# Cross attentions: one reciprocal for each half of a step's row sums, the first one behind the maxima

## The chip, the cores and the metric

The kernel runs on one core of one Trainium2 chip. The metric is the device time of one execution in microseconds (us), the median of several. The core's engines are PE (TensorE, matrix products and transposes; PEld is its weight load), DVE (VectorE), ACT (ScalarE), POOL (GpSimd) and SP (which issues the DMAs). Each runs its own queue in order; they wait for each other on semaphores. Matmuls write PSUM, in eight banks of 2 KB per partition; POOL works on SBUF.

## The reference, cut to what matters

The program is a Perceiver block of two layers over 16 batches of 64 latents of width 256 and a context of 1024 rows: cross attention, self attention and a feed-forward net, twice. The change touches the two cross attentions. With `qh`, `kh`, `vh` the projections split into 16 heads of 16 columns, each computes

```
logits = jnp.einsum('bhqd,bhkd->bhqk', qh, kh) / np.sqrt(DEPTH)
logits = logits + mask.astype(logits.dtype) * -1000000000.0   # first layer only
attn = jax.nn.softmax(logits, axis=-1)
out = jnp.einsum('bhqk,bhkd->bhqd', attn, vh)
...
return out @ Wo.T + bo
```

The softmax runs over 1024 keys. Its row sums, their reciprocals and the division of the exponentials are what is moved.

## The kernel before

**Stages.** `first_layer` (masked cross attention, 29.8 to 526 us of the profile), `linear_attention`, `int8_ffn`, `second_cross` (cross attention without a mask, 729 to 1184 us), `last_tiles`. All computing is done in fp32.

**Steps.** A cross attention has 64 steps, four for each batch; a step is a group of four heads for one batch: 2 halves (p = 0, 1) of 128 rows (2 heads by 64 queries) by 1024 keys. A step s passes through these operations, on the engine named:

- `scores` (PE, L722) fills banks 0 to 3. It waits for `max_ready` of step s - 1 in the first layer, for `exp_done` of step s - 1 in the second.
- `maxima` (DVE, L856 with the mask, which also writes the masked logits to SBUF; L859 without), one instruction for each half.
- `exponentials` (ACT, L802), one for each half, which also writes that half's row sums and then raises `exp_done`.
- `inverses` (DVE, L892): one reciprocal of both halves' sums, 128x2, and one increment of `inv_ready`.
- `normalise` (POOL, L655): two multiplications in place of 128x1024, one for each half, each raising `norm_ready`.
- `transposes` (PE, L732) of each half, one step later; `take_t_on_vector` (DVE, L869) copies half 0 and `take_t_on_scalar` (ACT, L813) copies half 1 out of PSUM.
- `times_v` (PE, L749) once for two steps, and `take_pv` (DVE, L880 and L883) of its result.

Beside these run the projections for later steps: `project_v` (PE, L681) and `take_v` (DVE, L841) in each step, `project_k` (PE, L667) and `take_k` (ACT, L772) where the batch's keys were not made ahead. In the second layer the keys of six batches are ready (`BATCHES`), so its steps s = 0 to 3, 12 to 15, 28 to 31 and 44 to 55 have no `project_k`; the last four steps of either layer have none either.

**Banks.** The results other than scores go round the four PSUM banks 4 to 7 (`Banks.open`): a new user of a bank waits until the fourth user before it has been copied out.

**The order within a step** is written by hand in each engine's loop. For DVE: `maxima`, `take_pv` in even steps, `take_v`, the two copies of step s - 1, `inverses`, and then in some steps one piece of preparing feed-forward weights. In the first layer these are int8 weights in three parts, started at s = 4, 16 and 28 (`IW_STEPS`), a piece per step; the pieces at s = 7, 19 and 31 are L443, those at s = 8, 20 and 32 are L450 (six instructions of 128x256 for the first two parts, two of 128x704 for the third). In the second layer they are fp4 weights, started at s = 4, 20 and 36 (`FW_STEPS`), eight pieces each, L173 to L181; the piece at s = 10, 26 and 42 is L180.

POOL's queue holds `normalise` of each step, and between them `convert_mask` (L648, first layer, once a batch) and `queries` (L638, once a batch).

Of the kernel before, what the change touches and what calls it, by code (L numbers as in the profile page):

```python
# [566 lines left out]
class CrossAttention:  # L567
# [81 lines left out]

    def normalise(self, pool, s):  # L650

        pool.wait_ge(self.inv_ready, s + 1)
        for p in range(2):
            x = 2 * (s % 2) + p
            pool.tensor_tensor(self.prob[:, x, :], self.prob[:, x, :], self.inv_sum[:, x:x + 1].broadcast_to([P, CTX]),  # L655
                               ALU.mult).then_inc(self.norm_ready, 1)

# [226 lines left out]
                                                 self.core.bank[:, x, S:2 * S], self.core.pick[:, 1:2],  # L884
                                                 self.picked[:, :], ALU.mult, ALU.add), ("pv", n))

    def inverses(self, dve, s):
        y = 2 * (s % 2)
        dve.wait_ge(self.exp_done, 2 * (s + 1))
        if s >= 2:  # L890
            dve.wait_ge(self.norm_ready, 2 * (s - 1))
        dve.reciprocal(self.inv_sum[:, y:y + 2], self.row_sum[:, y:y + 2]).then_inc(self.inv_ready, 1)  # L892

    def take_output(self, dve, t):
        dve.wait_ge(self.bias_added, 1)
# [11 lines left out]
def first_layer(core, ffn_weights, early):  # L907
# [3 lines left out]
    with ExitStack() as ctx:  # L911
# [7 lines left out]
        ca = CrossAttention(core, 0, True, banks, given, sb, sem)  # L919
# [116 lines left out]
        @block.vector  # L1036
        def _(dve):
            dve.memset(core.ones_row[:, :], 1.0).then_inc(identb, 1)
            dve.wait_ge(x_loaded, 16)
            ca.ln.on_vector(dve)  # L1040
            dve.wait_ge(const_loaded, 64)
            dve.tensor_copy(core.ident_bf[:, :], core.ident[:, :]).then_inc(identb, 1)
            ca.take_latents_on_vector(dve)
            dve.wait_ge(ca.wq_loaded, 32)
            ca.take_q_on_vector(dve, 0)
            dve.wait_ge(ca.wv_loaded, 32)
            for n in range(2):
                ca.take_v(dve, n)
            for s in range(STEPS + 3):
                if s < STEPS:  # L1050
                    ca.maxima(dve, s)
                if s % 2 == 0 and s >= 4:
                    ca.take_pv(dve, s // 2 - 2)
                if s + 2 < STEPS:
                    ca.take_v(dve, s + 2)
                if 1 <= s <= STEPS:
                    ca.take_t_on_vector(dve, s - 1, 0)
                if s < STEPS:
                    ca.inverses(dve, s)
                if s == Q_STEPS[1]:  # L1060
                    ca.take_q_on_vector(dve, 1)
                if s % 8 == 2 and s >= 10:
                    ca.take_output(dve, (s - 10) // 8)
                for x in range(3):
                    if 0 <= s - IW_STEPS[x] < ffn_weights.STEPS:
                        ffn_weights.step_on_vector(dve, x, s - IW_STEPS[x])
# [622 lines left out]
def second_cross(core, ffn_weights, early, given):  # L1689
# [3 lines left out]
    with ExitStack() as ctx:  # L1693
# [6 lines left out]
        ca = CrossAttention(core, 1, False, banks, given, sb, sem, early)  # L1700
# [88 lines left out]
        @block.vector  # L1789
        def _(dve):  # L1790
            ca.ln.on_vector(dve)
            ca.take_latents_on_vector(dve)
            dve.wait_ge(ca.wq_loaded, 32)
            ca.take_q_on_vector(dve, 0)
            dve.wait_ge(ca.wv_loaded, 32)
            for n in range(2):
                ca.take_v(dve, n)
            for s in range(STEPS + 3):
                if s < STEPS:
                    ca.maxima(dve, s)  # L1800
                if s % 2 == 0 and s >= 4:
                    ca.take_pv(dve, s // 2 - 2)
                if s + 2 < STEPS:
                    ca.take_v(dve, s + 2)
                if 1 <= s <= STEPS:
                    ca.take_t_on_vector(dve, s - 1, 0)
                if s < STEPS:
                    ca.inverses(dve, s)
                if s == Q_STEPS[1]:
                    ca.take_q_on_vector(dve, 1)  # L1810
                if s % 8 == 2 and s >= 10:
                    ca.take_output(dve, (s - 10) // 8)
                for x in range(3):
                    if 0 <= s - FW_STEPS[x] < 8:
                        ffn_weights.step_on_vector(dve, x, s - FW_STEPS[x])
# [670 lines left out]
```

## Time and profile before

| | us |
|---|---|
| median of 3 runs | 1401.79 (1398.05 to 1402.02) |
| the profiled execution, its own time | 1398.16 |
| its span, first to last instruction | 1396.3 |
| PE busy in the span | 1279.3 (92%) |
| DVE busy | 930.5 (67%) |
| ACT busy | 784.7 (56%) |
| POOL busy | 689.2 (49%) |

The span lies 1.9 us under the execution's own time, and that execution is 3.6 us under the median of the runs. A row of the timeline reads: start, duration, engine, line, operation, written tile <- read tiles, count; in brackets the idle time of the engine before it, and what ended that. Matmuls are pipelined and their ends are modelled.

### The profile page before, as it was taken

To read this page: it belongs to the slowest core of one execution; us is meant where nothing else is said; L and a number is where in the kernel's file an instruction comes from. 1 tells how busy PE (TensorE), PEld (TensorE's weight loads), DVE (VectorE), ACT (ScalarE), POOL (GpSimd) and SP (SyncE) were. 2 spreads that over 40 slices of the span, in tenths; PEclk is the share of its full clock that TensorE was granted. 3 is DMA by queue.
4 is the path that set the end of the run, shared out by engine and by line. 5 is a ranking of instruction groups with operands and counts; after the bars stand their busy time and mean duration, and the time that the engine had idled before them with its cause. 6 is when DMAs were issued, how large, how long until landed. Compare 5 with 4: busy or idle time off the path is not lost. (4 is left out here: it accounts for less than half of the span.)

```text
span 1396.3 us, 28298 instructions
## 1 busy us (share of the span) xinstructions
PE 1279.3 (92%) x11120; PEld 890.4 (64%) x11122; DVE 930.5 (67%) x1728; ACT 784.7 (56%) x1350; POOL 689.2 (49%) x383
## 2 busy tenths in 40 slices
PE   6999999999999999887879999999999997778876
PEld 3667666676676675555546677667667765655653
DVE  4685686765665654765857686777677766568774
ACT  3766656666666654554646666665666564344431
POOL 2755655566665652320036574665557665323311
PEclk9999999999999999999999999999999999688998
DMA  4322112111123002004521021031022300000000
GB/s 159 93 70 66 48 46 67 46 47 47 58 81 103 13 16 99 1 1 135 170 66 62 31 62 52 31 92 52 32 61 63 92 1 13 16 2 5 9 8 12
DMA packets 30530, 74.21 MB, mean 53 GB/s; under 512 B 4032, under 2 KB 16192, under 8 KB 26176
## 3 DMA queue, kind: packets, MB, share of 16 engines
q1 hardware_dynamic: 30400, 72.41, 16.9%
q8 instruction: 90, 1.47, 0.4%
q14 instruction: 40, 0.33, 0.1%
HBM read 65.06 MB, written 7.34 MB: 52 GB/s over the span
## 5 line engine op out<-in xcount | busy, mean ns | idle before, releaser
L655 POOL TENSOR_TENSOR ca_prob<-ca_prob,ca_inv_sum 128x1024 f32<-128x1024 f32 x256 | 493.2, 1948 | 345.8 <-DVE ca_inv_sum L892 345.8
L732 PEld LDWEIGHTS bank<-ident,ca_prob 128*128 128x128 f32 x2048 | 236.6, 141 | 85.1 <-issue 57.8
L732 PE MATMUL bank<-ident,ca_prob 128*128 128x128 f32 x2048 | 265.3, 274 | 13.7 <-POOL ca_prob L655 7.8
L856 DVE CUSTOM_DVE_ANT_0 ca_neg_logit<-bank,ca_mask_add 128x1024 f32<-128x1024 f32 x128 | 151.6, 1221 | 112.5 <-PE bank L722 81.4
L859 DVE TENSOR_REDUCE ca_neg_max<-bank 128x1 f32<-128x1024 f32 x128 | 150.6, 1218 | 79.1 <-PE bank L722 79.1
L802 ACT ACTIVATE ca_prob<-bank,ca_neg_max 128x1024 f32<-128x1024 f32 x128 | 142.7, 1115 | 88.5 <-DVE ca_neg_max L859 88.5
L802 ACT ACTIVATE ca_prob<-ca_neg_logit,ca_neg_max 128x1024 f32<-128x1024 f32 x128 | 146.8, 1149 | 72.8 <-DVE ca_neg_max L856 72.7
L869 DVE COPY ca_probT<-bank 128x512 f32<-128x512 f32 x256 | 163.5, 680 | 2.1 <-PE bank L732 2.1
L813 ACT ACTIVATE ca_probT<-bank 128x512 f32<-128x512 f32 x256 | 139.1, 595 | 24.8 <-PE bank L732 22.1
L722 PE MATMUL bank<-ca_kT,ca_q_blk 32*128 32x512 f32 x1024 | 146.0, 639 | 4.6 <-DVE ca_v L841 2.7
L772 ACT ACTIVATE ca_kT<-bank,ca_bk 64x512 f32<-64x512 f32 x128 | 87.4, 683 | 104.4 <-PE bank L667 103.5
L749 PEld LDWEIGHTS bank<-ca_probT,ca_v 128*32 128x32 f32 x4096 | 109.0, 110 | 48.1 <-issue 31.2
L667 PE MATMUL bank<-ca_ctxT,ca_wk 128*128 128x512 f32 x256 | 122.5, 603 | 11.7 <-DMA ca_bk<-in_L_xattn_bk 9.2
L749 PE MATMUL bank<-ca_probT,ca_v 128*32 128x128 f32 x4096 | 126.3, 276 | 1.4 <-ACT ca_probT L813 1.4
L681 PE MATMUL bank<-wv,ctxT 128*128 128x256 f32 x512 | 127.2, 392 | 0.0
L681 PE MATMUL bank<-ca_wv,ca_ctxT 128*128 128x256 f32 x512 | 127.2, 392 | 0.0
L681 PEld LDWEIGHTS bank<-wv,ctxT 128*128 128x128 f32 x512 | 92.2, 189 | 41.2 <-issue 31.3
L681 PEld LDWEIGHTS bank<-ca_wv,ca_ctxT 128*128 128x128 f32 x512 | 92.2, 189 | 41.2 <-issue 28.2
L772 ACT ACTIVATE ca_kT<-bank,ek_bk 64x512 f32<-64x512 f32 x80 | 54.6, 683 | 66.2 <-PE bank L667 65.6
L667 PE MATMUL bank<-ctxT,ek_wk 128*128 128x512 f32 x160 | 74.9, 593 | 2.1 <-PEq L100 2.1
L667 PEld LDWEIGHTS bank<-ca_ctxT,ca_wk 128*128 128x128 f32 x256 | 44.7, 194 | 45.8 <-issue 35.7
L841 DVE TENSOR_TENSOR ca_v<-bank,bv 128x512 f32<-128x512 f32 x64 | 43.8, 685 | 26.4 <-PE bank L681 26.4
(278 smaller groups left out, 1648.4 us busy)
## 6 DMA issues: line engine op xcount, KB each, us to landing
ca_ctxT<-in_ctxT SPq DMA_DIRECT2D x16, 1024.0 KB, 5.2
ctxT<-in_ctxT SPq DMA_DIRECT2D x16, 1024.0 KB, 4.9
ca_mask_i<-in_mask SPq DMA_DIRECT2D x32, 256.0 KB, 4.5
ek_ctxT<-in_ctxT SPq DMA_DIRECT2D x12, 512.0 KB, 5.5
early_k<-ek_out SPq DMA_DIRECT2D x48, 128.0 KB, 3.5
ca_kT<-early_k SPq DMA_DIRECT2D x12, 512.0 KB, 5.7
lat<-in_x SPq DMA_DIRECT2D x1, 1024.0 KB, 4.8
out<-lat SPq DMA_DIRECT2D x8, 128.0 KB, 1.9
```

The lines of the kernel that those rows point to most:

```text
L655: pool.tensor_tensor(self.prob[:, x, :], self.prob[:, x, :], self.inv_sum[:, x:x + 1].broadcast_to([P, CTX]), ALU.mult).then_inc(self.norm ...
L667: mm = pe.matmul(self.core.bank[:, x, :], self.wk[:, k, m * P:(m + 1) * P], self.ctxT[:, b % 2, k, half * HALF_CTX:(half + 1) * HALF_CTX], ...
L681: mm = pe.matmul(self.core.bank[:, x, r * D:(r + 1) * D], self.ctxT[:, b % 2, k, ch * P:(ch + 1) * P], self.wv[:, k, :], start=(k == 0), s ...
L722: mm = pe.matmul(self.core.bank[:, 2 * j + half, :], self.q_blk[rows, b % 2, u, :, :], self.kT[rows, b % 2, u, :], start=True, stop=True, ...
L732: tr = pe.transpose(self.core.bank[:, x, n * P:(n + 1) * P], self.prob[:, 2 * (s % 2) + p, (4 * h + n) * P:(4 * h + n + 1) * P], self.core ...
L749: mm = pe.matmul(self.core.bank[32 * j:32 * j + 32, x, 0:P], self.v[:, b % 2, ch, m * P + 32 * j:m * P + 32 * j + 32], self.probT[:, n % 2 ...
L772: op = act.activation(self.kT[half * S:(half + 1) * S, b % 2, 2 * m + r, :], self.core.bank[r * S:(r + 1) * S, x, :], ACT.Identity, bias=s ...
L802: act.activation(self.prob[:, y, :], source, ACT.Exp, bias=self.neg_max[:, y:y + 1], scale=-1.0 if self.masked else 1.0, accum_out=self.ro ...
L813: self.banks.free(act.activation(self.probT[:, n % 2, 4 * h:4 * h + 4, 2 * (s % 2) + p, :], self.core.bank[:, x, :].rearrange("p (n q) -> ...
L856: dve.tensor_tensor_reduce(self.neg_logit[:, p, :], scores, self.mask_add[:, b % 2, :], -1.0, BIG, ALU.add, ALU.min, self.neg_max[:, y:y + ...
L859: dve.tensor_reduce(self.neg_max[:, y:y + 1], scores, AX.X, ALU.max, negate=True).then_inc(self.max_ready, 1)
L869: self.banks.free(dve.tensor_copy(self.probT[:, n % 2, 4 * h:4 * h + 4, 2 * (s % 2) + p, :], self.core.bank[:, x, :].rearrange("p (n q) -> ...
```

## The change

`inverses` becomes `inverse(dve, s, p)` for one half: a reciprocal of 128x1 that waits for that half's exponentials alone and, as its buffer is used again after two steps, for that half's `normalise` two steps ago. Half 0 is called right behind `maxima`, half 1 where both stood before. `normalise` waits for each half's own increment, ahead of each multiplication, where it waited once for both. Both cross attentions are changed in the same way.

```diff
     def normalise(self, pool, s):
-        pool.wait_ge(self.inv_ready, s + 1)
         for p in range(2):
             x = 2 * (s % 2) + p
+            pool.wait_ge(self.inv_ready, 2 * s + p + 1)
             pool.tensor_tensor(self.prob[:, x, :], self.prob[:, x, :], self.inv_sum[:, x:x + 1].broadcast_to([P, CTX]),
...
-    def inverses(self, dve, s):
-        y = 2 * (s % 2)
-        dve.wait_ge(self.exp_done, 2 * (s + 1))
+    def inverse(self, dve, s, p):
+        y = 2 * (s % 2) + p
+        dve.wait_ge(self.exp_done, 2 * s + p + 1)
         if s >= 2:
-            dve.wait_ge(self.norm_ready, 2 * (s - 1))
-        dve.reciprocal(self.inv_sum[:, y:y + 2], self.row_sum[:, y:y + 2]).then_inc(self.inv_ready, 1)
+            dve.wait_ge(self.norm_ready, 2 * (s - 2) + p + 1)
+        dve.reciprocal(self.inv_sum[:, y:y + 1], self.row_sum[:, y:y + 1]).then_inc(self.inv_ready, 1)
...
                 if s < STEPS:
                     ca.maxima(dve, s)
+                    ca.inverse(dve, s, 0)
                 if s % 2 == 0 and s >= 4:
                     ca.take_pv(dve, s // 2 - 2)
...
                 if s < STEPS:
-                    ca.inverses(dve, s)
+                    ca.inverse(dve, s, 1)
```

**DVE's queue at s = 7 of the first layer**, from that step's maxima to the weight piece behind it, before (ca_v is the value projection, ca_probT the transposed probabilities, wi_raw the int8 weights):

```order
L856 ISA ca_neg_logit,ca_neg_max<-bank,ca_mask_add 128x1024 [waits ca0_exp_done]
L856 ISA ca_neg_max 128x1
L841 TENSOR_TENSOR ca_v<-bank,ca_bv 128x512 [waits ca0_filled4,ca0_filled5]
L869 COPY ca_probT<-bank 128x4x128 [waits ca0_filled5]
L869 COPY ca_probT<-bank 128x4x128 [waits ca0_filled6]
L892 RECIPROCAL ca_inv_sum<-ca_row_sum 128x2 [waits ca0_norm_ready,ca0_exp_done]
L443 TENSOR_SCALAR ca_wi_raw<-ca_wi_raw,ca_wi_inv 128x256 [waits ca0_wi_step]
L443 TENSOR_SCALAR ca_wi_raw<-ca_wi_raw,ca_wi_inv 128x256 x5
```

The same place now:

```order
L856 ISA ca_neg_logit,ca_neg_max<-bank,ca_mask_add 128x1024 [waits ca0_exp_done]
L856 ISA ca_neg_max 128x1
L892 RECIPROCAL ca_inv_sum<-ca_row_sum 128x1 [waits ca0_norm_ready,ca0_exp_done]
L841 TENSOR_TENSOR ca_v<-bank,ca_bv 128x512 [waits ca0_filled4,ca0_filled5]
L869 COPY ca_probT<-bank 128x4x128 [waits ca0_filled5]
L869 COPY ca_probT<-bank 128x4x128 [waits ca0_filled6]
L892 RECIPROCAL ca_inv_sum<-ca_row_sum 128x1 [waits ca0_norm_ready,ca0_exp_done]
L443 TENSOR_SCALAR ca_wi_raw<-ca_wi_raw,ca_wi_inv 128x256 [waits ca0_wi_step]
L443 TENSOR_SCALAR ca_wi_raw<-ca_wi_raw,ca_wi_inv 128x256 x5
```

A reciprocal with a wait stands ahead of the copy of the value projection; nothing else changes place.

**DVE's queue at s = 10 of the second layer**, before (fw_raw is the fp4 weights):

```order
L859 TENSOR_REDUCE ca_neg_max<-bank 128x1 x2
L880 TENSOR_SCALAR ca_picked<-bank,small 128x64
L883 SCALAR_TENSOR_TENSOR ca_attnT<-bank,small,ca_picked 128x64
L841 TENSOR_TENSOR ca_v<-bank,bv 128x512
L869 COPY ca_probT<-bank 128x4x128 x2
L892 RECIPROCAL ca_inv_sum<-ca_row_sum 128x2
L897 TENSOR_TENSOR lat<-bank,lat 128x256
L180 SCALAR_TENSOR_TENSOR ca_fw_raw<-ca_fw_raw,ca_fw_e 128x1536
```

and now:

```order
L859 TENSOR_REDUCE ca_neg_max<-bank 128x1 x2
L892 RECIPROCAL ca_inv_sum<-ca_row_sum 128x1
L880 TENSOR_SCALAR ca_picked<-bank,small 128x64
L883 SCALAR_TENSOR_TENSOR ca_attnT<-bank,small,ca_picked 128x64
L841 TENSOR_TENSOR ca_v<-bank,bv 128x512
L869 COPY ca_probT<-bank 128x4x128 x2
L892 RECIPROCAL ca_inv_sum<-ca_row_sum 128x1
L897 TENSOR_TENSOR lat<-bank,lat 128x256
L180 SCALAR_TENSOR_TENSOR ca_fw_raw<-ca_fw_raw,ca_fw_e 128x1536
```

In an even step the new reciprocal stands ahead of `take_pv` too.

**POOL's queue over two steps of the first layer**, before:

```order
L638 TENSOR_TENSOR ca_q_blk<-ca_q,small 128x512
L655 TENSOR_TENSOR ca_prob<-ca_prob,ca_inv_sum 128x1024 [waits ca0_inv_ready]
L655 TENSOR_TENSOR ca_prob<-ca_prob,ca_inv_sum 128x1024
L655 TENSOR_TENSOR ca_prob<-ca_prob,ca_inv_sum 128x1024 [waits ca0_inv_ready]
L655 TENSOR_TENSOR ca_prob<-ca_prob,ca_inv_sum 128x1024
L648 TENSOR_SCALAR ca_mask_add<-ca_mask_i 128x1024 [waits ca0_max_ready,ca0_mask_loaded]
```

and now (four multiplications in one row, each with its wait):

```order
L638 TENSOR_TENSOR ca_q_blk<-ca_q,small 128x512 [waits ca0_scores_ready]
L655 TENSOR_TENSOR ca_prob<-ca_prob,ca_inv_sum 128x1024 [waits ca0_inv_ready] x4
L648 TENSOR_SCALAR ca_mask_add<-ca_mask_i 128x1024 [waits ca0_max_ready,ca0_mask_loaded]
L655 TENSOR_TENSOR ca_prob<-ca_prob,ca_inv_sum 128x1024 [waits ca0_inv_ready] x4
L638 TENSOR_TENSOR ca_q_blk<-ca_q,small 128x512 [waits ca0_scores_ready]
```

POOL's order is the same; each multiplication has a wait of its own.

## Rows read from the trace of the kernel before

**Rows 1.** The page: the span, and busy time of each engine with its share.

```profile
span 1396.3 us, 28298 instructions
...
PE 1279.3 (92%) x11120; PEld 890.4 (64%) x11122; DVE 930.5 (67%) x1728; ACT 784.7 (56%) x1350; POOL 689.2 (49%) x383
```

**Rows 2.** Windows of 20 us: busy of PE, PEld, DVE, ACT, POOL; clock, DMA share, GB/s.

```profile
80.00:100.00 20.00, 18.89 (x154) 12.61 (x152) 19.96 (x33) 9.92 (x17) 12.25 (x7) 1.00 0.08 24
...
340.00:360.00 20.00, 20.00 (x224) 14.36 (x217) 12.51 (x25) 13.37 (x23) 12.60 (x7) 1.00 0.26 80
```

**Rows 3.** Waits, whole span: engine, line <- what it waited for, total us, times, longest.

```profile
POOL ca_prob L655 <- DVE ca_inv_sum L892: 345.8, 123, 7.1
...
ACT ca_prob L802 <- DVE ca_neg_max L859: 88.5, 63, 5.0
...
PE bank L732 <- POOL ca_prob L655: 7.8, 13, 1.2
```

**Rows 4.** Timeline of a plain odd step of the first layer, s = 23.

```profile
210.08 0.69 DVE L841 TENSOR_TENSOR ca_v<-bank,ca_bv 128x512 f32<-128x512 f32 x1
210.11 0.18 ACT L802 ACTIVATION_READ_ACCUMULATOR ca_prob<-ca_neg_logit,ca_neg_max 128x1 f32 x1
...
212.07 1.04 PE L732 MATMUL bank<-ident,ca_prob 128*128 128x128 f32 x8
212.11 3.75 POOL L655 TENSOR_TENSOR ca_prob<-ca_prob,ca_inv_sum 128x1024 f32<-128x1024 f32 x2 [2.26 <-DVE ca_inv_sum L892]
```

**Rows 5.** Timeline of the first layer's steps s = 7 to 9, the first int8 part.

```profile
83.49 0.15 DVE L892 RECIPROCAL ca_inv_sum<-ca_row_sum 128x2 f32<-128x2 f32 x1
83.56 4.92 DVE L443 TENSOR_SCALAR ca_wi_raw<-ca_wi_raw,ca_wi_inv 128x256 f32<-128x256 f32 x6
...
83.72 3.82 POOL L655 TENSOR_TENSOR ca_prob<-ca_prob,ca_inv_sum 128x1024 f32<-128x1024 f32 x2 [2.04 <-DVE ca_inv_sum L892]
...
88.40 1.21 DVE L856 CUSTOM_DVE_ANT_0 ca_neg_logit<-bank,ca_mask_add 128x1024 f32<-128x1024 f32 x1
...
91.42 1.96 PE L667 MATMUL bank<-ca_ctxT,ca_wk 128*128 128x512 f32 x4 [0.95 <-DVE ca_attnT L883]
...
93.06 5.52 DVE L450 TENSOR_SCALAR ca_wi_whole<-ca_wi_raw 128x256 bf16<-128x256 f32 x6
...
101.61 1.16 PE L732 MATMUL bank<-ident,ca_prob 128*128 128x128 f32 x8 [1.77 <-DVE ca_v L841]
```

**Rows 6.** All instructions of line 450: count, duration ns min/median/max, first and last start.

```profile
L450 DVE TENSOR_SCALAR ca_wi_whole<-ca_wi_raw x14: 271/814/2216, 93.1 to 285.3; 128x256 bf16<-128x256 f32 x12, 128x704 bf16<-128x704 f32 x2
```

**Rows 7.** Timeline of the second layer's steps s = 10 and 11, the first fp4 part.

```profile
803.51 2.72 DVE L180 SCALAR_TENSOR_TENSOR ca_fw_raw<-ca_fw_raw,ca_fw_e 128x1536 f32<-128x1536 f32 x1
...
804.57 2.56 POOL L638 TENSOR_TENSOR ca_q_blk<-ca_q,small 128x512 f32<-128x512 f32 x1
...
809.24 1.16 PE L732 MATMUL bank<-ident,ca_prob 128*128 128x128 f32 x8 [0.59 <-DVE ca_v L841]
```

**Rows 8.** Timeline of the second layer without key projections, s = 49 and 53.

```profile
1081.58 2.02 PE L732 MATMUL bank<-ident,ca_prob 128*128 128x128 f32 x16
...
1106.11 0.68 DVE L841 TENSOR_TENSOR ca_v<-bank,bv 128x512 f32<-128x512 f32 x1
...
1106.90 1.09 PE L732 MATMUL bank<-ident,ca_prob 128*128 128x128 f32 x8 [0.33 <-POOL ca_prob L655]
```

**Rows 9.** Timeline of the second layer's last two steps.

```profile
1170.75 0.20 ACT L802 ACTIVATION_READ_ACCUMULATOR ca_prob<-bank,ca_neg_max 128x1 f32 x1
...
1172.35 3.75 POOL L655 TENSOR_TENSOR ca_prob<-ca_prob,ca_inv_sum 128x1024 f32<-128x1024 f32 x2 [0.95 <-DVE ca_inv_sum L892]
...
1176.15 1.09 PE L732 MATMUL bank<-ident,ca_prob 128*128 128x128 f32 x8 [0.70 <-POOL ca_prob L655]
```

**Rows 10.** Timeline of the first layer's last two steps.

```profile
507.56 3.75 POOL L655 TENSOR_TENSOR ca_prob<-ca_prob,ca_inv_sum 128x1024 f32<-128x1024 f32 x2 [1.46 <-DVE ca_inv_sum L892]
...
511.37 1.50 PE L732 MATMUL bank<-ident,ca_prob 128*128 128x128 f32 x8 [0.76 <-POOL ca_prob L655]
```

More of the change, by code:

```diff
@@ L1800, in _ @@
                     ca.maxima(dve, s)
+                    ca.inverse(dve, s, 0)
                 if s % 2 == 0 and s >= 4:
@@ L1807, in _ @@
                 if s < STEPS:
-                    ca.inverses(dve, s)
+                    ca.inverse(dve, s, 1)
                 if s == Q_STEPS[1]:
```

## Prediction, made before the changed kernel was run

> **What bounds the kernel now.** I read the page first: PE is busy 92% of the span, DVE 67%, POOL 49% [rows 1]. Then the windows of 20 us: in plain stretches of a cross attention PE has no idle time at all (340 to 360 us), while around the int8 weight pieces DVE is full, 19.96 of 20, and PE falls to 18.89 [rows 2]. So a plain step is bound by PE and cannot get shorter by this change; only the places can in which PE waits. The waits show how little is directly at stake. POOL's multiplication waits 345.8 us for the reciprocal, which looks like a large prize, but PE waits only 7.8 us, 13 times, for that multiplication [rows 3]. In the plain step s = 23 the pair of multiplications starts at 212.11, and PE's next transposes of it stand a step later: the delay is hidden [rows 4]. The change must be judged at four kinds of places: the weight pieces, the steps without key projection, the last steps of each layer, and wherever the new wait on DVE is not covered.
>
> **The new wait.** Half 0's reciprocal waits for half 0's exponential, which starts when the first maximum is done and runs beside the second. In rows 4 the exponential's row sum is out at 210.11 + 0.18 = 210.29, and DVE's next work (`take_v`) starts at 210.08. So the reciprocal can start some 0.25 later than DVE is free, and takes a further 0.07 before the next starts (83.49 to 83.56 [rows 5]): X = 0.3 us, at the most 0.4 if all of its 0.15 counts. Queued behind it on DVE: `take_pv`, `take_v`, the two copies, the second reciprocal, the weight piece, the next maxima; PE waits for the first two through their banks. The second reciprocal replaces one that was there; 128 small instructions more are 128 x 0.07 = 9 us of DVE, inside the slack.
>
> The Trainium skill ("VectorE: DVE Perf Modes", The DRAIN you can't avoid) says that a vector instruction starts only once the one before has emptied the pipe. By that X would be 0.4, not 0.3, and the sum below about 1.5 us worse; the row shows 0.07 from start to start, so I keep 0.3.
>
> **Plain steps, 0 us.** In s = 23 `take_v` would end at 210.77 + 0.3 = 211.1. The transposes that reuse its bank start at 212.07 [rows 4]. Covered with 1.0 to spare; if the cover were gone, a tenth of a us more in X would cost a tenth in each of some 45 odd steps.
>
> **Int8 weight pieces, -3.4 us.** Here DVE binds. A piece of 128x256 takes 271 ns alone and up to about 2 us otherwise (the median is 814, the maximum belongs to 128x704) [rows 6]. Six need 4.92 and 5.52 us where six free ones would need some 1.6 [rows 5]; the excess appears exactly under POOL's pair of multiplications (83.72, 3.82 us): one instruction is held back for each multiplication. So each multiplication that lies beside these pieces costs DVE about 1.7 us. The change lets half 0's multiplication start behind the maxima, some 1.7 us ahead, beside copies out of PSUM. Those do not suffer: `take_v` at 1106.11 runs beside POOL's pair and takes 0.68, as elsewhere [rows 8, 4]. Only half 1's still meets the weight piece.
> At s = 7 half 0's multiplication starts near 82.2 and ends near 84.1, just as the pieces begin at 83.9. They wait 0.2, then half 1's gets its turn, and they end near 87.45, against 88.40 [rows 5]: 0.95 earlier, X included. At s = 8 X is paid again: `take_pv` 0.64 earlier, so PE's wait of 0.95 at 91.42 falls to 0.3. The pieces of s = 8 start 0.64 earlier and meet one multiplication less (1.7), give back 0.2 where they wait for the other: 98.50 becomes about 96.4 for the maxima behind them (93.06 + 5.52 less overlap). Less X again, `take_v` is 1.7 to 1.8 earlier; PE's wait of 1.77 at 101.61, for work that itself comes 0.64 sooner, falls to about 0.7 [rows 5]. That block gives 1.7. The second part (s = 19 to 21) repeats it, step by step at the same distances: together 3.4. Bounds: 0.6 less than nothing for each block (X twice, if both multiplications still fall on the pieces), and all of the 0.95 + 1.77, 5.4 in all. I take 3.4, since the lengths in rows 5 fit one held instruction for each multiplication.
>
> The Trainium skill ("SBUF — State Buffer", Who interferes with whom) has the mechanism: GpSimd and VectorE share one port pair, held by whoever issued first for a whole instruction, and a vector operation with at most one SBUF input outside the two-port modes is free of it. The trace agrees on both counts (271 ns against some 2 us, and 0.68 unchanged). If the pair shared bandwidth in place of locking, this term would be near 0.
>
> **Third int8 part, +0.3 us.** At s = 30 DVE is late with the query copies (`take_q_on_vector`), `take_pv` comes late to PE, and X falls on that, with no weight piece moved.
>
> **Fp4 weight pieces, -1.2 us.** L180 (two SBUF inputs, 128x1536) takes 2.72 us at 803.51 because POOL's second multiplication runs until 804.6; then `queries` is drawn out to 2.56 in turn [rows 7]. Now half 1's multiplication stands alone behind the second reciprocal and ends half of the pair's 3.75 sooner, near 802.8, and `queries` near 803.9 (2.56 less the 1.5 for which L180 holds it), so L180 is held some 0.35, not 1.1, and the maxima come 0.7 earlier. X takes 0.3 of it back; PE's wait of 0.59 at 809.24 shrinks by 0.4. Three parts (s = 10, 26, 42): 1.2. The other fp4 pieces end no later than DVE's next idle time.
>
> **Steps without key projection, +0.8 us.** In seven odd steps (s = 53 is the one in the rows; also s = 13, 45, 55, 61, and s = 2 of the second layer, s = 61 of the first) PE waits 0.33 for POOL [rows 8]. That wait goes. But what is late next is `take_v`: with five bank users in such a step, the last transposes reuse the bank of `take_v`, which ends at 1106.79 and would end at 1107.1. I get 0.15 back in each of the seven, 1.0. In the seven others like s = 49, where 16 transposes run through in 2.02 without a wait [rows 8], X is nearly bare: 0.25 each, 1.8. Net +0.8; bounds -2 and +3.
>
> **The last steps, -2.5 us.** Nothing covers the chain there. In the second layer the last pair of multiplications starts at 1172.35, and PE takes half 1 at 1176.15 [rows 9]. Half 0's row sum is out at 1170.95, so half 0 runs from 1171.2 to 1173.1 and half 1 from there to 1175.0: 1.1 earlier. In the first layer the pair at 507.56 ends at 511.31, and PE goes on at 511.37 [rows 10]. Half 0's sum is ready 1.4 before the pair in rows 9, and 0.3 more here, where `take_pv` stands between too: near 505.9. So half 0 runs from 506.1 to 508.0, and half 1 from there to 509.9: 1.4 earlier. Behind that only PE's own work follows. Bounds 1.5 to 3.
>
> **The sum.** -3.4 + 0.3 - 1.2 + 0.8 - 2.5 = -6.0 us. Against the execution's own 1398.16 (its span 1396.3 and 1.9 around it) this gives 1392.2. That execution is 3.6 under the median, so against 1401.79 the median would be 1395.8.
>
> **The rivals.**
> (a) *The multiplications fall on the weight pieces as before.* Half 1's may hold DVE as often as the pair did, and half 0's may start too late to be gone. Then the int8 term is +1.2, the fp4 term +0.9, and with +0.3, +0.8 and -2.5 the sum is +0.7: 1402.5. For it: at s = 7 half 0's ends 0.2 behind the start of the pieces. Against it: held instructions are counted one for each multiplication. 25%.
> (b) *The exponential comes late and DVE stands still for it* (slower). ACT has the copies of transposes and keys in the same queue; were it still busy with these when the first maximum is done, X would grow by that much. It decides from X = 1.3 in plain steps, and from 0.4 in the 14 steps without key projection and at 7 weight steps. At X = 1.0 those cost 14 x 0.7 + 7 x 0.7 = 15 more than in my sum: 1411; at 0.7 about 1404 to 1406. I put it at 1408. Against it: ACT idles before nearly every first exponential, 63 times in 64 steps in the second layer, 88.5 us [rows 3]. 7%.
> (c) *The weight pieces come clear altogether.* If DVE gets in ahead of half 1's multiplication each time, and all waits of the int8 and fp4 steps go, the sum is -5.4 + 0.3 - 1.8 + 0.8 - 2.8 = -8.9: 1392.9. 13%.
> (d) *POOL does not start earlier*, since some other event holds it. In its queue only `inv_ready` stands before the multiplication, and it idles 345.8 us for that [rows 3]. It would leave X alone: +4, 1406. 2%.
>
> **How the numbers follow.** The forecast, 1395.8, has 53%. The range takes in the forecast with its bounds (1391 to 1400), (c) and most of (a): 1390.5 to 1402.5. A measurement of this kernel can tell about 0.3%, 4.2 us, from no change. Faster by more: most of the forecast (0.48) and (c) (0.12): 0.60. Within: the rest of the forecast, (a), a piece of (b): 0.32. Slower: (b), (d) and scatter: 0.08.
>
> **What would show it.** Right: line 655 waits for the reciprocal in two separate waits; the six L450 at s = 8 take near 4 us, not 5.52; L180 takes about 2.0; PE's waits of 0.95 and 1.77 fall to 0.3 and 0.7; no wait of PE for L655 except at either end; PE's transposes of the last half start 1 us after a shorter chain; the reciprocals' own wait on DVE is about 0.25 each, 25 to 30 us in all. Wrong: the six pieces stay at 5 us (a), the wait on DVE averages above 0.5 (b), or PE gets idle time in plain steps.

## The result, and the profile after

The changed kernel takes 1396.51 us (median of 20 runs, 1391.45 to 1398.59), the kernel before beside it 1398.83 (20 runs, 1397.89 to 1402.29): ratio 0.9976, interval [0.9967, 0.9985], so 3.4 us less, 2.1 to 4.6 by the interval. Predicted were 6.0 less. The profiled execution took 1395.99 with a span of 1394.0, 2.3 under that of before.

The page, as [rows 1]: DVE has 128 instructions more and 14 us more of work (the sum said 9), and PE's busy time rose by 4.3 us with the same 11120 matmuls. That rise will matter.

```profile
span 1394.0 us, 28550 instructions
...
PE 1283.6 (92%) x11120; PEld 892.7 (64%) x11122; DVE 944.2 (68%) x1856; ACT 784.1 (56%) x1350; POOL 687.7 (49%) x383
```

Waits over the whole span after, as [rows 3] (engine, line <- what it waited for: us, times, longest). PE waited 13 times for POOL's multiplication, now 3 times. It waits for the copy of the value projection, which is behind the new reciprocal, 15 times where it did so 5 times, though for 3.8 us in all and not 5.2:

```profile
POOL ca_prob L655 <- DVE ca_inv_sum L892: 340.9, 181, 6.2
...
DVE ca_inv_sum L892 <- ACT ca_prob L802: 12.6, 67, 0.7
...
PE bank L732 <- DVE ca_v L841: 3.8, 15, 0.6
...
PE bank L732 <- POOL ca_prob L655: 1.9, 3, 0.9
```

The timeline of s = 7 to 9 of the first layer after, as [rows 5] (start, us, engine, line, operation; in brackets the idle time before and what ended it):

```profile
82.19 0.16 DVE L892 RECIPROCAL ca_inv_sum<-ca_row_sum 128x1 f32<-128x1 f32 x1 [0.17 <-ACT ca_prob L802]
82.27 0.69 DVE L841 TENSOR_TENSOR ca_v<-bank,ca_bv 128x512 f32<-128x512 f32 x1
...
84.08 0.15 DVE L892 RECIPROCAL ca_inv_sum<-ca_row_sum 128x1 f32<-128x1 f32 x1
84.14 3.29 DVE L443 TENSOR_SCALAR ca_wi_raw<-ca_wi_raw,ca_wi_inv 128x256 f32<-128x256 f32 x6
87.35 1.21 DVE L856 CUSTOM_DVE_ANT_0 ca_neg_logit<-bank,ca_mask_add 128x1024 f32<-128x1024 f32 x1
...
92.34 3.82 DVE L450 TENSOR_SCALAR ca_wi_whole<-ca_wi_raw 128x256 bf16<-128x256 f32 x6
96.09 1.21 DVE L856 CUSTOM_DVE_ANT_0 ca_neg_logit<-bank,ca_mask_add 128x1024 f32<-128x1024 f32 x1
...
82.44 3.79 POOL L655 TENSOR_TENSOR ca_prob<-ca_prob,ca_inv_sum 128x1024 f32<-128x1024 f32 x2 [2.36 <-DVE ca_inv_sum L892]
90.12 1.89 POOL L655 TENSOR_TENSOR ca_prob<-ca_prob,ca_inv_sum 128x1024 f32<-128x1024 f32 x1 [3.89 <-DVE ca_inv_sum L892]
92.51 2.06 POOL L655 TENSOR_TENSOR ca_prob<-ca_prob,ca_inv_sum 128x1024 f32<-128x1024 f32 x1 [0.49 <-DVE ca_inv_sum L892]
...
99.53 1.16 PE L732 MATMUL bank<-ident,ca_prob 128*128 128x128 f32 x8 [0.40 <-DVE ca_v L841]
```

All instructions of lines 443 and 450 after, two answers (count, duration ns min/median/max, first and last start, forms), the second as [rows 6]:

```profile
L443 DVE TENSOR_SCALAR ca_wi_raw<-ca_wi_raw,ca_wi_inv x14: 337/342/2214, 84.1 to 273.6; 128x256 f32<-128x256 f32 x12, 128x704 f32<-128x704 f32 x2
...
L450 DVE TENSOR_SCALAR ca_wi_whole<-ca_wi_raw x14: 273/287/2220, 92.3 to 281.6; 128x256 bf16<-128x256 f32 x12, 128x704 bf16<-128x704 f32 x2
```

The reader is to see three things. The multiplication of half 0 begins at 82.44, not at 83.72, and lies beside copies that it doesn't disturb. The six L443 take 3.29 us, not 4.92, and the six L450 3.82, not 5.52: in both only one multiplication still holds them up (beside the last L450 pieces runs the mask conversion, before and after), and the median L450 takes 287 ns where it took 814. And PE's two waits of 0.95 and 1.77 have become none and 0.40.

**Where the time went.** Steps are measured from PE's first score matmul of a step to the next step's. Summed over the 63 intervals of a layer, and with the tail of each layer up to its last addition of the residual (L897), two executions each of before and of after give:

| stretch, us | before | after | difference |
|---|---|---|---|
| first layer, 63 steps | 477.41, 477.41 | 473.00, 473.06 | -4.4 |
| first layer, tail | 18.18, 18.19 | 16.05, 16.04 | -2.1 |
| second layer, 63 steps | 438.13, 438.16 | 438.68, 438.73 | +0.6 |
| second layer, tail | 15.48, 15.49 | 14.34, 14.45 | -1.1 |
| end of the second layer, from the span's start | 1182.75, 1183.03 | 1175.66, 1176.10 | -7.0 |
| last stage, from there to the span's end | 213.55, 216.17 | 218.34, 213.70 | scatters |

Between the two executions of a kernel the attentions repeat within 0.1 us, and they give 7.0 us. But 1.6 of the first layer's tail is not what the moved multiplication gives. In both executions of before PE ran at 1.2 GHz there for some 3 us. A kernel of experiment 5, the kernel before with ten memsets added in the last stage only, has the first layer unchanged, and ran that place at full clock: its tail is 16.58, not 18.18. At one clock the changed tail is 0.5 shorter, and the change gives the attentions some 5.4. The rows stand at "Last steps" below.

The last stage, which the change doesn't touch, takes 213.5 to 218.3 in single executions of either kernel. At the median it seems to take back some 4: the median span less the end of the second layer is 213.8 before (50 runs on four chips) and 218.2 after (20 runs). The end of the second layer comes from two profiled executions of each kernel, and others lie up to 2 us off, so these lengths are good to some 2 us.

### The profile page after: what moved, and what is told of

Its sections match the earlier page's. It is cut to its first block and busy times, and to the rows that moved or that the text cites. A ratio compares the mean times of both kernels' runs of the same rounds, so it can differ in the third digit from the quotient of the medians.

```text
span 1394.0 us, 28550 instructions
## 1 busy us (share of the span) xinstructions
PE 1283.6 (92%) x11120; PEld 892.7 (64%) x11122; DVE 944.2 (68%) x1856; ACT 784.1 (56%) x1350; POOL 687.7 (49%) x383
## 5 line engine op out<-in xcount | busy, mean ns | idle before, releaser
L749 PEld LDWEIGHTS bank<-ca_probT,ca_v 128*32 128x32 f32 x4096 | 108.0, 110 | 49.6 <-issue 33.6
L749 PE MATMUL bank<-ca_probT,ca_v 128*32 128x128 f32 x4096 | 125.1, 274 | 3.1 <-DVE ca_probT L869 1.7
L722 PEld LDWEIGHTS bank<-ca_kT,ca_q_blk 32*128 32x128 f32 x1024 | 40.1, 183 | 31.1 <-issue 27.4
```

The source lines that it names most:

```text
L722: mm = pe.matmul(self.core.bank[:, 2 * j + half, :], self.q_blk[rows, b % 2, u, :, :], self.kT[rows, b % 2, u, :], start=True, stop=True, ...
L749: mm = pe.matmul(self.core.bank[32 * j:32 * j + 32, x, 0:P], self.v[:, b % 2, ch, m * P + 32 * j:m * P + 32 * j + 32], self.probT[:, n % 2 ...
```

## The experiments

Two questions: is the gain the moved multiplication, less the exposed wait (theory A), and what happens in the last stage? (Theory B, in the texts below, is that both layers share the gain.) "Mark" is the end of the second layer's attention in the profiled execution (1182.75 before, 1175.66 after); the ratio is to the kernel before on the same chip.

| kernel | median us | ratio [95%] | mark | last stage, profiled | span median less mark |
|---|---|---|---|---|---|
| first layer alone | 1393.10 | 0.9953 [0.9940, 0.9965] | 1177.57 | 216.3 | 213.7 |
| second layer alone | 1402.26 | 1.0007 [0.9993, 1.0020] | 1182.64 | 217.9 | 217.4 |
| wait for both | 1409.17 | 1.0067 [1.0055, 1.0079] | 1190.83 | 215.9 | 216.4 |
| behind `take_v` | 1390.11 | 0.9944 [0.9930, 0.9957] | 1173.82 | 213.6 | 214.2 |
| even steps | 1388.97 | 0.9920 [0.9908, 0.9933] | 1172.13 | 215.3 | 214.8 |
| even steps, again | 1388.36 | 0.9933 [0.9916, 0.9949] | 1170.33 | 214.9 | 216.0 |
| joint in the last 16 | 1396.46 | 0.9979 [0.9970, 0.9988] | 1177.03 | 215.8 | 217.0 |

By the last column's measure the kernel before has 215.45 on the chip of the first three rows and of "even steps", 213.95 on those of "behind `take_v`" and of the last row, and 213.55 on that of "even steps, again".

**1. The first layer alone, and the second alone.** The layer left out keeps its joint reciprocal, which counts two up:

```diff
-                    ca.inverse(dve, s, 0)
...
-                    ca.inverse(dve, s, 1)
+                    ca.inverses(dve, s)
```

> The first cross attention is changed, the second keeps one reciprocal for both halves. The mark is the last residual addition of the second cross attention (before: 1182.75 us of the trace, changed kernel: 1175.66, 7.1 earlier). Theory A (the gain is made in the first layer by weight pieces that meet one multiplication less, and at the two ends): the first layer keeps its steps s = 8, 9, 20, 21 shorter by 4.6 and its end by 2.1, the second layer gains nothing, so the mark comes 6.5 earlier, near 1176.3. Theory B (the layers share the gain, about half each): near 1179. The whole time: by A between 1391 and 1399, as the last stage does not follow the mark one for one; if it did, 1392.3 against a median of 1398.8.

> The second cross attention is changed, the first keeps one reciprocal. Theory A: in its steps the gain at the fp4 pieces (1.26 in s = 11, 27, 43) and where PE waited for POOL (0.7) is lost again in the odd steps without key projection (1.5) and in s = 29 and 30 (1.0), +0.55 in all, and its end gives 1.1: the mark near 1182.2, the whole time within 0.3% of before. Theory B: mark near 1179.5.

The first layer alone gives 5.2 us at the mark and 0.5% in time. The second alone gives 0.1 at the mark, and its time is that of before. So what gain the time shows is the first layer's. In the first, the steps s = 8, 9, 20 and 21 shorten by 0.96, 1.37, 0.94 and 1.36 and s = 30 lengthens by 0.37, as in the whole change. In the second alone, seven steps lose 2.4 together, s = 11, 27 and 43 gain 1.6, six others gain 1.0, and the tail gains 1.1: the layer is 1.3 shorter, where 0.5 was expected from its share in the whole change. The start of the program and the stage between the layers took 1.1 of this back in that execution. Its untouched first layer shows the slow stretch of the kernel before in another place: s = 22 is 1.6 longer, and the tail 1.6 shorter, 16.58. With four pads (experiment 5) it is s = 10, and the tail is 16.58 again.

**2. The wait without the gain.** Both reciprocals as in the change, but POOL waits for both ahead of the first multiplication:

```diff
-        pool.wait_ge(self.inv_ready, s + 1)
+        pool.wait_ge(self.inv_ready, 2 * s + 2)
```

> Both reciprocals stand as in the changed kernel, but POOL waits for both before its first multiplication, so nothing starts earlier and only the wait on VectorE is added. Theory A (the gain comes from when the first multiplication runs): X = 0.24 falls on both int8 parts twice, on s = 30, on s = 11, 27, 43 and on the odd steps without key projection; six L450 pieces at s = 8 take 5.5 again; mark 4 to 6 later than before, near 1187. Rival (the gain comes from the half-sized wait or from other instructions' places on VectorE): mark at or under 1182.75.

The mark is 8.1 later than before, more than the 4 to 6 expected, and the whole 0.67% slower. The steps are 2.7 longer in the first layer and 4.5 in the second. Where the wait shows once and whole, the step is 0.31 to 0.34 longer; where it shows twice, as at s = 8 and s = 20, 0.67 and 0.70. That measures X: 0.31 to 0.35. The expectation had taken it as 0.24. The six L450 take 5.52 again. No step of the pieces became shorter, so the earlier multiplication is what gives the change its gain. PE's waits in this kernel show the late copy, 8.0 us against 3.8 in the changed kernel:

```profile
POOL ca_prob L655 <- DVE ca_inv_sum L892: 353.4, 123, 6.7
...
DVE ca_inv_sum L892 <- ACT ca_prob L802: 12.6, 67, 0.7
...
PE bank L732 <- DVE ca_v L841: 8.0, 7, 2.1
```

**3. The first reciprocal behind `take_v`.** In every step it stands after the two copies that PE waits for, and ahead of the transposes' copies:

```diff
                 if s < STEPS:
                     ca.maxima(dve, s)
-                    ca.inverse(dve, s, 0)
...
+                if s < STEPS:
+                    ca.inverse(dve, s, 0)
```

> As the changed kernel, but the first half's reciprocal stands behind the copy of the value projection (line 841), not ahead of it. Theory A: no wait on VectorE is left in a plain or odd step, so the odd steps without key projection and s = 29 lose nothing; the first multiplication starts 0.6 to 1.5 later, so at s = 7 it still lies on the int8 pieces and their 3.3 us go back towards 4.0, with s = 8 at 4.2 or more: mark between 1174 and 1178. Rival (the place behind the maxima itself is what counts for the gain): mark at 1180 or later.

Mark 1173.82 and 0.56% faster: 1.8 better at the mark than the change. The second layer's steps are 2.4 shorter than before, where the change made them 0.6 longer, since the wait is covered by `take_v`. The multiplications start later: the first layer's s = 9 and 21 gain 0.90 where the change gained 1.37.

**4. The early reciprocal only where it pays.** The even steps (with the weight pieces of s = 8, 10, 20, 26 and 42), s = 61 and 63, and s = 7 and 19 of the first layer; the joint one elsewhere, so in nearly all odd steps and in those where ScalarE or VectorE is late with the queries (s = 30, and 28 of the second layer):

```diff
+EARLY0 = (set(range(0, STEPS, 2)) - {30}) | {7, 19, 61, 63}
+EARLY1 = (set(range(0, STEPS, 2)) - {28, 30}) | {61, 63}
...
-                    ca.inverse(dve, s, 0)
+                    if s in EARLY0:
+                        ca.inverse(dve, s, 0)
...
-                    ca.inverse(dve, s, 1)
+                    if s in EARLY0:
+                        ca.inverse(dve, s, 1)
+                    else:
+                        ca.inverses(dve, s)
```

> The first reciprocal stands behind the maxima only in even steps (less s = 30 of both layers and s = 28 of the second), at s = 7 and 19 of the first layer, and in the last three steps; elsewhere one reciprocal of both halves stands where it stood before. Theory A: the odd steps' exposed wait goes (s = 9, 21: 0.24 each, s = 15, 31, 47: 0.32 each, 49, 51, 53: 0.6 together, s = 11, 27, 43: 0.24 each, s = 29 and 30: 1.0, s = 30 of the first layer 0.37) and all gains stay: mark 3.5 to 4.3 earlier than the changed kernel's, near 1171.7. Rival (the wait is hidden, and odd steps lose for another reason): mark near 1175.7 or later.

> The kernel with the early reciprocal in even steps alone, a second time. Theory C: second cross attention ends within 0.5 us of 1172.13, last stage 214.5 to 216 us (215.27). Rival: the stage differs by more than 1.5 us from it. The ratio to before should again be near 0.992 by either; below 0.990 or above 0.995 would say that the first ratio was partly luck.

Theory A holds: the steps are 5.4 and 4.2 us shorter than before, none is longer by more than 0.2, and the mark lies 10.6 earlier. Its ratios, 0.9920 and, on another chip, 0.9933, are better than the change's 0.9976; against experiment 3's 0.9944 the second is within the noise. In the two profiles the steps sum to 472.00 and 472.03, 433.96 and 433.99. The marks are 1.8 apart all the same, not within 0.5 as expected, from the start of the program and the stage between the layers. So the same kernel has 214.8 and 216.0 in the last column, 0.7 under before on one chip and 2.5 over it on the other: that measure can't tell 1 or 2 us.

**5. The last stage later.** Memsets of 128x1024 in a scratch tile, each 1.19 us behind the last, at the head of DVE's last stage. Four or ten in the kernel before, ten in the changed one:

```diff
+            for n in range(4):
+                dve.memset(pad[:, :], 0.0).then_inc(padded, 1)
+                dve.wait_ge(padded, n + 1)
```

> The kernel before, with 4 memsets of 128x1024 of VectorE (some 0.6 to 1.1 us each) ahead of the last stage's first operation. Theory C (the last stage's length depends on the stretches in which the clock is granted at half, and these depend on what went before): the time moves by something other than the pads' own 2.5 to 4 us, between -2 and +9, and the stage's length from its first row statistics to the last addition changes by half of the change of its time at the low clock. Rival D (the last stage has one length; the 4.8 us are scatter): time = before + the pads' time, within 1 us.

> The kernel before, with 10 such memsets. Theory C: before + 6 to 10 of pads, off by up to 5 us either way, with the stage's length again moving by half of its time at the low clock. Rival D: before + the pads' time, within 1 us.

> The changed kernel with 10 such memsets, so that its last stage starts about when that of the kernel before starts (7.1 us back). Theory C, if the time of the start decides: the stage is as long as in the kernel before (213 us from mark to end, 218 in the changed kernel), and the whole time is 1398 to 1400. If it is what TensorE did before the start that decides, the stage's length differs from both. Rival D: changed kernel + the pads' time, 1403.

In these texts theory C is that the stage's length follows from the clock, and this from what ran before, and D that the stage has one length, to which a pad adds itself. 4.8 us of pad cost the kernel before 8.2 (1.0059 [1.0047, 1.0072]), 11.9 cost it 14.5 (1.0106 [1.0092, 1.0120]), and the changed kernel with 11.9 is 8.5 over before (1.0061 [1.0048, 1.0073]), as much as its own -3.4 lets one expect. So theory D fails for the kernel before, whose time rises by 3.4 and 2.6 more than its pads, where it allowed 1. By the median span less the mark and the pad, the stage is 215.1, 215.6 and 214.0 long, but the first of these rests on a mark 2.1 later than in the kernel before. Nor does the start alone seem to decide: with the second layer changed alone, the stage starts as in the kernel before (1184.17, 1184.28) and takes 217.4, where before has 215.45 on that chip. That is 2 us apart, at the edge of what the measure can tell.

**6. The same two kernels again.**

> The changed kernel a second time, unchanged: it tells how much of the last stage's length belongs to the kernel and how much to the execution. Theory C (the stage follows from what ran before it, so it is a property of the kernel): second cross attention ends within 0.5 us of 1175.66, last stage from there to the span's end 217.5 to 219 us, as in the first profile (218.34). Rival (the stretches of low clock fall differently in each execution): the stage differs by more than 1.5 us from 218.34, and the 4.8 us given back there are not the change's own.

> The kernel before a second time, unchanged. Theory C: second cross attention ends within 0.5 us of 1182.75 and the last stage takes 213 to 214.5 us (213.55 in the first profile). Rival (scatter between executions): the stage lies nearer the changed kernel's 218.3, 1.5 us or more from 213.55.

The theory that the stage is the kernel's own fell: 213.70 after, 216.17 before. The two lengths have nearly changed places, while the marks repeat within 0.45. The window over the whole last stage says what differs (span of the window; busy us and count of PE, PEld, DVE, ACT, POOL; clock, DMA share, GB/s). Before, in its first profile:

```profile
1182.80:1396.30 213.50, 160.64 (x1392) 120.62 (x1392) 138.19 (x301) 79.27 (x141) 60.89 (x42) 0.83 0.03 10
```

Before, again:

```profile
1183.00:1399.20 216.20, 163.70 (x1392) 122.77 (x1392) 137.91 (x301) 79.36 (x141) 60.74 (x42) 0.83 0.03 10
```

After, in its first profile:

```profile
1175.70:1394.00 218.30, 165.24 (x1392) 124.34 (x1392) 137.76 (x301) 79.35 (x141) 60.70 (x42) 0.82 0.03 10
```

After, again:

```profile
1176.10:1389.80 213.70, 160.34 (x1392) 120.43 (x1392) 138.07 (x301) 79.28 (x141) 60.89 (x42) 0.84 0.03 10
```

The same 1392 matmuls keep PE busy for 160.3 to 165.2 us; DVE, ACT and POOL take the same to 0.5. Between the last two PE's busy time differs by 4.9 and the stage by 4.6, at a granted clock of 0.84 and 0.82. Both levels, 2.4 and 1.2 GHz, occur in the stage; the slow stretches last some 3 to 17 us, and which matmuls fall into one differs. By the clock's records these four executions spend 72, 75, 79 and 69 us of the stage at 1.2 GHz, in the order above: the last two differ in it by 10 us, and in the stage by 4.6. In windows of 10 us over the start of the stage, after in its first profile:

```profile
1188.00:1198.00 10.00, 6.54 (x44) 6.12 (x44) 4.75 (x6) 3.39 (x5) 3.53 (x3) 0.63 0.00 0
...
1228.00:1238.00 10.00, 10.00 (x110) 6.95 (x107) 5.92 (x13) 3.84 (x8) 3.79 (x2) 0.76 0.01 2
```

and after, again:

```profile
1188.00:1198.00 10.00, 5.19 (x50) 4.83 (x52) 5.97 (x9) 3.42 (x5) 4.74 (x3) 0.83 0.00 0
...
1228.00:1238.00 10.00, 9.91 (x114) 6.88 (x110) 5.81 (x14) 6.31 (x10) 4.42 (x3) 0.97 0.01 2
```

At 0.63 it got through 44 matmuls in 6.54 us of busy time, at 0.83 through 50 in 5.19.

**7. Is it the last steps ahead of the stage?** The change, but with the joint reciprocal in s = 48 to 63 of the second layer:

```diff
+EARLY1 = set(range(48))
```

> The changed kernel, but steps 48 to 63 of the second cross attention have the joint reciprocal of before. By the step lengths the mark (end of the second cross attention) moves by 1.1 for the last steps and by -0.1 for the exposed waits given back: 1176.7. What it tells apart is the last stage's typical length, which over the runs so far is near 214 us for the kernel before and with only the first layer changed, and near 217 to 218.5 us wherever the second layer is changed throughout (span medians less mark). Theory E (it follows from what PE does in the last steps ahead of the stage): the stage is near 214 again, so the spans centre on about 1391 and the time on 1393. Rival (it hangs on something earlier, or on when the stage begins): the stage stays near 218, spans centre on 1395 and the time on 1397.

The mark is as expected, 1177.03; the spans lie at 1392.4 to 1395.8 with a median of 1394.0, so the stage keeps 217.0. Theory E fell: before has 213.95 on that chip. Whether the changed kernel typically has a longer last stage, and why, is **open**. Its median of 218.2 is 4.4 over that of before, the ratio says that between 2.4 and 4.9 of the 7.0 us don't arrive in the time, and no experiment ties this to the stage's start or to the last 16 steps. A single execution can leave its kernel's median by 4.5 us, and the measure itself is uncertain by 2.

## Why the prediction was right, and where not

In direction, and in size within its range, it was right. That the forecast of 1395.8 lies 0.7 from the measured 1396.51 is luck: it was counted from a median of three runs, 1401.79, that is 3.0 over the median of 20 (1398.83), and the 6.0 taken from it are too many against the 3.4 that the ratio shows. The outcome held likeliest, faster by more than 4.2 us (0.60), didn't come; it was the next one (0.32). The sum of its terms, -6.0, stands against -7.0 in the attentions, where it was made, or -5.4 at one clock. Point by point:

- **X, 0.3 us at a step where it shows: right**, 0.31 to 0.35 (experiment 2). The value of 0.4 that I weighed against it from the Trainium skill ("VectorE: DVE Perf Modes", The DRAIN you can't avoid) is too high: behind the reciprocal of 82.19 the next instruction starts at 82.27. The sum of the reciprocal's own waits, which I gave as 25 to 30 us, is 12.6 in 67 times: in the second layer the gap is 0.14 (maxima end at 801.06, reciprocal at 801.20 in the rows below), and the waits don't list it.
- **Int8 pieces, -3.4: mechanism right, size too small.** They gave 4.6. Step s = 7 begins 0.25 later in the trace of after than in that of before. Less this, the pieces ended at 87.2 (predicted 87.45) and the next maxima began at 95.8 (predicted 96.4); the six L450 took 3.82 (predicted near 4). In all four groups each multiplication that starts beside the pieces holds one of them for some 2 us, which fits the lock that the Trainium skill describes ("SBUF — State Buffer", Who interferes with whom). The step that was mis-sized is the remaining wait of PE: 0.3 and 0.7 predicted, 0 and 0.40 measured, in each of two blocks. Part of it is the 0.2 for which the first piece was to be held: it ran in 337 ns. With that, rival (a) fell.
- **Third part, +0.3: right**, s = 30 is 0.37 longer.
- **Fp4 pieces, -1.2: right**, -0.54, -0.54 and -0.19, together 1.27, though not in three equal parts. L180 takes 1.87, against 2.72 in [rows 7] and "about 2.0" in the prediction, and PE's wait of 0.59 is gone:

```profile
794.29 1.89 POOL L655 TENSOR_TENSOR ca_prob<-ca_prob,ca_inv_sum 128x1024 f32<-128x1024 f32 x1 [1.25 <-DVE ca_inv_sum L892]
...
796.92 1.87 DVE L180 SCALAR_TENSOR_TENSOR ca_fw_raw<-ca_fw_raw,ca_fw_e 128x1536 f32<-128x1536 f32 x1
798.72 2.34 DVE L859 TENSOR_REDUCE ca_neg_max<-bank 128x1 f32<-128x1024 f32 x2
801.20 0.16 DVE L892 RECIPROCAL ca_inv_sum<-ca_row_sum 128x1 f32<-128x1 f32 x1
```

- **Last steps, -2.5: right in the second layer, wrong in the first, with luck in the total.** The second layer's tail is 1.1 shorter (predicted 1.1). In the first, the pair of multiplications ended 4.12 behind the last score matmul and ends 2.64 behind it now: 1.48 (predicted 1.4). But the step "Behind that only PE's own work follows" fails: `times_v` (L749) needs the copies of half 0's transposes too, and DVE makes these only behind the last maxima and the new reciprocal. PE waits 0.89 for them, and of the 1.48 only 0.53 is left. The other 1.6 of the tail's 2.1 is the clock. Before, `times_v` ran in a slow stretch:

```profile
511.00:516.00 5.00, 4.63 (x73) 3.94 (x74) 1.14 (x3) 2.25 (x4) 3.98 (x3) 0.66 0.01 3
...
507.19 1.14 PE L722 MATMUL bank<-ca_kT,ca_q_blk 32*128 32x512 f32 x8
...
512.79 3.16 PE L749 MATMUL bank<-ca_probT,ca_v 128*32 128x128 f32 x64
```

 The same code in the kernel before with ten pads at the far end of the program, at full clock:

```profile
511.00:516.00 5.00, 4.62 (x80) 4.08 (x81) 1.72 (x5) 2.62 (x5) 3.98 (x3) 1.00 0.02 3
...
507.20 1.14 PE L722 MATMUL bank<-ca_kT,ca_q_blk 32*128 32x512 f32 x8
...
512.40 1.95 PE L749 MATMUL bank<-ca_probT,ca_v 128*32 128x128 f32 x64
```

 And after:

```profile
505.00:510.00 5.00, 3.59 (x77) 2.93 (x76) 3.34 (x9) 3.36 (x6) 3.63 (x3) 1.00 0.00 0
...
503.07 1.14 PE L722 MATMUL bank<-ca_kT,ca_q_blk 32*128 32x512 f32 x8
...
507.74 1.95 PE L749 MATMUL bank<-ca_probT,ca_v 128*32 128x128 f32 x64 [0.89 <-DVE ca_probT L869]
```

 `times_v` starts 5.20 behind the last scores at full clock before, and 4.67 after. A stretch of the same length appears in all five profiles whose first layer is that of before: twice here, once each at s = 10 and s = 22, where it costs 1.6 too, and once just behind the tail. In the eight with the changed first layer (the change, again, and experiments 1, 3, 4, 5 and 7) none falls inside the layer. Whether that is the change's doing is open.
- **Steps without key projection, +0.8: too small, 1.7 measured.** s = 2, 13, 45, 55 and 61 gave 0.17 each and the first layer's s = 61 0.14, as "0.15 each" had it; but s = 53, the one whose rows the term was read from, is 0.17 longer, since its transposes now wait 0.51 for `take_v` where they waited 0.33 for POOL:

```profile
1089.62 0.65 PE L732 MATMUL bank<-ident,ca_prob 128*128 128x128 f32 x4 [0.15 <-DVE ca_v L841]
...
1101.71 0.66 PE L732 MATMUL bank<-ident,ca_prob 128*128 128x128 f32 x4 [0.51 <-DVE ca_v L841]
```

 With the second layer changed alone s = 53 was 0.17 shorter as foretold, and s = 43 gained 0.54, not 0.19; the 0.35 between the two kernels is not explained. Of the steps like s = 49, which were to lose 0.25, s = 49 and 51 lost 0.26 and 0.17, and s = 15, 31 and 47 lost 0.32 each. Up to here the sum is +0.7.

 **The step that failed is s = 29, with s = 30 behind it**, +0.81 and +0.21: they have no key projection either, and the term priced such steps at 0.25. This is rival (b)'s mechanism in one place. ScalarE has four copies of the query projection (L790) ahead of the exponential there. Before, the first exponential started at 938.01, 0.6 behind the end of the first maximum, and nobody waited for it:

```profile
936.25 2.35 DVE L859 TENSOR_REDUCE ca_neg_max<-bank 128x1 f32<-128x1024 f32 x2 [2.54 <-PE bank L722]
938.53 0.68 DVE L841 TENSOR_TENSOR ca_v<-bank,bv 128x512 f32<-128x512 f32 x1
...
935.21 2.77 ACT L790 ACTIVATE ca_q<-bank,bq 64x512 f32<-64x512 f32 x4 [1.07 <-PE bank L703]
938.01 1.12 ACT L802 ACTIVATE ca_prob<-bank,ca_neg_max 128x1024 f32<-128x1024 f32 x1
```

 After, the reciprocal waits for it, `take_v` behind the reciprocal, and PE for that:

```profile
928.74 2.36 DVE L859 TENSOR_REDUCE ca_neg_max<-bank 128x1 f32<-128x1024 f32 x2 [2.54 <-PE bank L722]
931.72 0.16 DVE L892 RECIPROCAL ca_inv_sum<-ca_row_sum 128x1 f32<-128x1 f32 x1 [0.63 <-ACT ca_prob L802]
931.80 0.69 DVE L841 TENSOR_TENSOR ca_v<-bank,bv 128x512 f32<-128x512 f32 x1
...
927.70 2.77 ACT L790 ACTIVATE ca_q<-bank,bq 64x512 f32<-64x512 f32 x4 [1.07 <-PE bank L703]
930.49 1.11 ACT L802 ACTIVATE ca_prob<-bank,ca_neg_max 128x1024 f32<-128x1024 f32 x1
...
932.55 0.66 PE L732 MATMUL bank<-ident,ca_prob 128*128 128x128 f32 x4 [0.65 <-DVE ca_v L841]
```

 With the joint reciprocal at these two steps (experiment 4) they are as long as before. I had put ACT's 63 idle times in 64 steps [rows 3] against it, and the one step left over is where it failed.
- **Plain steps, 0 us: right.** No step with a key projection, other than those of the weight pieces and s = 30 of the first layer above, moved by more than 0.1.
- **The step that cost most: "against its own time ... this gives 1392.2".** The sum took all of the rest of the program as unchanged. The attentions ended 7.0 earlier, and the time shows 3.4 of it. At the median the last stage gave back some 4 by a measure good to 2; in the first profile this came with the same instructions at a lower granted clock. The cause stays open. The second layer, whose steps and tail together should have saved some 1.4 by the terms of the prediction, saved 0.5, and changed alone it saved nothing in the time (experiment 1).

## What to carry to other kernels

An instruction that waits belongs where its engine would idle anyway or where what is queued behind it is urgent to nobody: here the early reciprocals of the even steps and a few others brought all the gain, and taking back the rest made 7.0 us at the end of the attentions into 10.6 (12.4 in its second profile). Look for the steps where the awaited engine has something else ahead in its queue, not at its average idle time. Where a chain is said to have nothing behind it, list every input of the next instruction: here a copy on another engine took back 0.9 of 1.5 us. And read a change of a few tenths of a per cent stage by stage, with the granted clock beside each stage. Two executions that agree don't rule the clock out: the 1.6 us at the first layer's tail stood in both of before, and a stage full of waits moved by 4.6 us between two executions of one kernel.

## What the runs showed of the hardware that I had not expected

Steps bound by PE repeat from execution to execution to 0.06 us in 477, unless a slow stretch of the clock falls among them: one of some 3 us cost 1.6 us at s = 10, at s = 22 or in the first layer's tail, in the same code. A stage with many waits of PE doesn't repeat: its matmuls took 160.3 to 165.2 us for the same work, at a granted clock of 0.84 to 0.82. And with six pieces of 128x256 in a row on VectorE, each multiplication of 128x1024 beside them on GpSimd costs some 1.7 us, nearly its own 1.9: 4.92 with two against 3.29 with one for the six L443, 5.52 against 3.82 for the six L450.
